# Adding the bias of B on TensorE instead of in VectorE's drive instruction

## The chip, the cores and the metric

The kernel runs on one core of one Trainium2 chip. The metric is device time in microseconds (us) of one execution; lower is better. The kernel before takes 645.9 us, the median of three runs between 644.82 and 645.93.

## The reference

One layer of a selective state-space block followed by a feed-forward block, in fp32, over 32 sequences of 256 tokens with 128 features. Cut to what matters here:

```
u  = silu(conv3(layernorm(x)))
BC = u @ W_bc + b_bc ;  B, C = split(BC)          # 16 states each
dt = softplus((u @ W_dt + b_dt) @ W_dtp + b_dtp)
h[t,d,n] = exp(A[d,n]*dt[t,d]) * h[t-1,d,n] + B[t,n]*x[t,d]*dt[t,d]
y[t,d]   = sum_n C[t,n]*h[t,d,n] + D[d]*x[t,d]    # x here is the normalised input
x2 = x + y ;  out = x2 + ffn(layernorm(x2))
```

B carries a bias, `b_bc[:16]`, that is not zero. The term B·x·dt is called the drive below.

## The kernel before

The 8192 tokens are worked in 16 chunks of 512. All five engines run a written-out program of steps; in a step a chunk stands in one of six stages (front, coefficients, scan, back, feed-forward, tail), so six chunks are in flight. Inside a step each engine walks 16 slots, and tables (`PE_AT`, `ACT_AT`, `DVE_AT`, `POOL_AT`) say after which slot it does the work of the other stages. Nothing reorders at run time: each engine's queue runs in the order written, with semaphore waits.

The scan holds 128 features x 16 states as 16 blocks of 128 partitions. A block k of group n = k // 4 takes:

- TensorE fills a PSUM bank with B of four states spread over the partitions (`fill_B`, L846): one fp32 matmul per four blocks, two banks in turn.
- ScalarE makes the decays exp(A·dt) (L482), up to eight blocks ahead.
- VectorE makes the drive (L677), two blocks at a time: (B + bias) times dt·x, where the bias is a column of constants, one value per partition; B comes from PSUM, dt·x from SBUF (`rep`, spread by DMA), the result goes to PSUM. Then it runs the scan of each of the two blocks (L686).
- GpSimd multiplies two finished blocks at a time by C (`gated`, L438, 128x1024), and TensorE sums over the states (L853).

Around the scan, VectorE also takes the statistics of three normalisations (L697 to L705, and L753 to L761 for the third), the residual (L737), the drive's inputs (L727, L729) and the result (L770). GpSimd, in its own order, does a front normalisation (L376 to L386), the back one (L393 to L403), the tail's (L410) and a constant for the result (L416): in a step it first raises the front variance to a power (L376, which needs VectorE's L705), then pairs 0 and 1 of `gated`, then the front's z (L386) and the constant, then pairs 2 to 7 with the rest between.

TensorE's slot 8 transposes z, slot 9 fills B for the last group and transposes the finished y of the chunk before (all transposes are L878); VectorE's L737 reads that transpose. At the start SP issues the loads of constants, of the first two chunks of x (L292) and of one row `b2r`.

The lines that the change touches are the drive:

```
v.scalar_tensor_tensor(driven[drive_bank(k)][:, :], B_ps[n % 2][:, :], col("bB")[:, n:n + 1],
                       rep[:, m.base % 2, k % GROUPS, 1], ALU.add, ALU.mult).then_inc(s_driven, 1)
```

and the fill, a single matmul with `start=True, stop=True`.

Of the kernel before, what the change touches and what calls it, by code (L numbers as in the profile page):

```python
# [30 lines left out]
P = 128  # L31
# [47 lines left out]
COLS = {}  # L79
_at = 0  # L80
for _name, _n in (("conv", 3), ("bC", 1), ("bdtp", 1), ("D", 1), ("g1", 1), ("lb1", 1),
                  ("b1", HC), ("g2", HC), ("lb2", HC), ("Alog", BLOCKS), ("bB", SUB),
                  ("wBC", 2 * NSTATE), ("w1T", HID), ("w2T", HID)):
    COLS[_name] = (_at, _n)
    _at += _n
# [36 lines left out]
def preln_ssm_ffn(nc, x, cols, dt_rows, b2_row, out, n_chunks):  # L122
# [11 lines left out]
    with ctx:  # L134

        consts = sb("consts", [P, NCOLS])
        dtw = sb("dtw", [8, 2 * P + 1])
        b2r = sb("b2r", [1, P])
        ident = sb("ident", [P, P])
        ones = sb("ones", [P, P])  # L140
        avg = sb("avg", [P, P])
# [84 lines left out]
        s_crow, s_cstored, s_c = sem("C_ready"), sem("C_stored"), sem("C_spread")  # L226
        s_dt, s_dtx = sem("dt_ready"), sem("dtx_ready")
        s_bps = sem("B_psum")
        s_decay, s_driven, s_state = sem("decay_ready"), sem("driven_ready"), sem("state_ready")
        s_gated, s_sum, s_skip = sem("gated_ready"), sem("quad_summed"), sem("skip_term")  # L230
        s_y, s_ytps, s_x2 = sem("y_ready"), sem("yT_psum"), sem("x2_ready")
# [52 lines left out]
        @block.sync  # L284
        def _(sp):
            for q in (0, 1):
                sp.sem_inc(s_out[q], 16)

            def load_front(h):
                q = h.base % 2  # L290
                wait(sp, s_z, h.times(1, -1))
                sp.dma_start(xf[:, q], chunk(x_v, h)).then_inc(s_xf[q], 16)  # L292

            sp.dma_start(consts[:, 0:FIRST_COLS], cols[:, 0:FIRST_COLS]).then_inc(s_consts, 16)
            load_front(Item(0))
            sp.dma_start(dtw[:, :], dt_rows).then_inc(s_consts, 16)
            sp.dma_start(consts[:, FIRST_COLS:], cols[:, FIRST_COLS:]).then_inc(s_weights, 16)
            sp.dma_start(b2r[:, :], b2_row).then_inc(s_weights, 16)

            def store(h):  # L300
                wait(sp, s_res, h.times(1, 1))
                sp.dma_start(chunk(out_v, h), ob[:, h.base % 2]).then_inc(s_out[h.base % 2], 16)

            def step(s):
                h = s + COEF
                qh = h.base % 2

                def store_C():
                    wait(sp, s_gated, h.times(PAIRS, -PAIRS))
                    wait(sp, s_crow, h.times(1, 1))  # L310
                    sp.dma_start(c_dram[qh], c_rows[:, :]).then_inc(s_cstored, 16)

                def spread_C():
                    wait(sp, s_cstored, h.times(16, 16))
                    rows = c_dram[qh].rearrange("(n m) t -> n (m t)", n=GROUPS)
                    sp.dma_start(C_rep[:, qh].rearrange("p m t -> p (m t)"),
                                 rows.unsqueeze(0).broadcast_to([REP, GROUPS, SUB * CHUNK])).then_inc(s_c, 16)

                def spread_dt():
                    wait(sp, s_state, h.times(BLOCKS, -BLOCKS))  # L320
                    wait(sp, s_dtx, h.times(1, 1))
                    for g in range(GROUPS):
                        rows = drive_in[REP * g:REP * g + REP].rearrange("p a t -> p (a t)")
                        sp.dma_start(rep[:, qh, g].rearrange("p a t -> p (a t)"),
                                     rows.unsqueeze(1).broadcast_to([REP, GROUPS, 2 * CHUNK])
                                     ).then_inc(s_rep[qh], 16)

                if live(s, FRONT) and not at_start(s, -FRONT):
                    load_front(s + FRONT)
                if live(s, COEF):  # L330
                    spread_dt()
                    store_C()
                    spread_C()
                if live(s, SCAN):
                    wait(sp, s_x2, s.times(1, 0))
                    sp.dma_start(xb[:, :, :], chunk(x_v, s)).then_inc(s_xb, 16)
                if live(s, TAIL - 1):
                    store(s + (TAIL - 1))

            steps(step, sp)  # L340
            store(Item(LAST))
            for q in (0, 1):
                sp.wait_ge(s_out[q], 16 + 16 * (n_chunks // 2))
# [3 lines left out]
        def _(pool):  # L347
            g = nc.gpsimd
            g.memset(ident[:, :], 0.0)
            g.memset(gather[:, :], 1.0)  # L350
            g.memset(ones[:, :], 1.0)
            g.memset(minus_half[:, :], -0.5)
            g.memset(pick_sum[:, :, :], 0.0)
# [2 lines left out]
            for n in range(2):  # L356
                g.memset(pick_sum[:, n, 16 * n:16 * n + 16], 1.0)
            g.affine_select(out=ident[:, :], in_=ident[:, :], compare_op=ALU.not_equal, fill=1.0,
                            base=0, pattern=[[-1, P]], channel_multiplier=1).then_inc(s_pool, 1)

            def gather_matrix():

# [5 lines left out]
            def step(s):  # L368
# [58 lines left out]
                for pair in range(PAIRS):  # L427
                    if pair == at["z"] and live(s, FRONT):
                        norm_ready()
                    if pair == at["zz"] and live(s, BACK):  # L430
                        back_ready()
                    if live(s, SCAN):
                        wait(pool, s_state, s.times(BLOCKS, 2 * pair + 2))
                        if pair % 2 == 0:
                            wait(pool, s_sum, s.times(ROUNDS_I, pair // 2 + 1 - 4))
                        if pair == 0:
                            wait(pool, s_c, s.times(16, 16))
                        g.tensor_tensor(  # L438
                            gated[:, pair // 2, 2 * (pair % 2):2 * (pair % 2) + 2, :],
                            state[:, pair % 4, :, :],  # L440
                            C_rep[:, q, pair // 2, :].unsqueeze(1).broadcast_to([P, 2, CHUNK]),
                            ALU.mult).then_inc(s_gated, 1)
                    if pair == at["z"] and live(s, FRONT):
                        norm_z()
                    if pair == at["zz"] and live(s, BACK):
                        back_zz()
                    if pair == at["residual_const"] and live(s, TAIL):
                        residual_const()
                    if pair == at["rstd_back"] and live(s, BACK):
                        rstd_back()  # L450
                    if pair == at["rstd_tail"] and live(s, TAIL):
                        rstd_tail()
# [5 lines left out]
        def _(act):  # L458
# [11 lines left out]
            def step(s):  # L470
# [79 lines left out]
                for k in range(BLOCKS):  # L550
# [19 lines left out]
                        pre_ln()  # L570
                    if k == at["C"] and live(s, COEF):
                        copy_C()
                    if k == at["square1"] and live(s, TAIL):
                        square(1)
                    if k == at["y"] and live(s, BACK):
# [23 lines left out]
        def _(dve):  # L599
# [65 lines left out]
            def step(s):  # L665
# [4 lines left out]
                def drive_block(m, k):  # L670
                    n = k // GROUPS
                    wait(dve, s_state, m.times(BLOCKS, k + 1 - DRIVE_BANKS))
                    if k % GROUPS == 0:
                        wait(dve, s_bps, m.times(SUB, n + 1))
                    if k == 0:
                        wait(dve, s_rep[m.base % 2], m.halves(16 * GROUPS, 16 * GROUPS))
                    v.scalar_tensor_tensor(driven[drive_bank(k)][:, :], B_ps[n % 2][:, :], col("bB")[:, n:n + 1],  # L677
                                           rep[:, m.base % 2, k % GROUPS, 1],
                                           ALU.add, ALU.mult).then_inc(s_driven, 1)

                def scan_block(k):
                    wait(dve, s_decay, s.times(BLOCKS, k + 1))
# [133 lines left out]
        def _(pe):  # L816
# [11 lines left out]
            def constant_products():  # L828
                pe.wait_ge(s_dve, SETUP_GAINS)
                for c in range(HC):  # L830
                    mm(y_ps[:, 4 + c:5 + c], wq[:, 0, c * P:(c + 1) * P], col("lb1"), start=True, stop=True)
                for c in range(HC):
                    mm(y_ps[:, P:2 * P], avg[:, :], w2g[:, c], start=(c == 0), stop=(c == HC - 1))
                for c in range(HC):
                    mm(y_ps[:, 2 * P:3 * P], lb2m[:, c], wq[:, 1, c * P:(c + 1) * P], start=(c == 0), stop=False)
                mm(y_ps[:, 2 * P:3 * P], ones[0:1, :], b2r[:, :], start=False, stop=True).then_inc(s_pe, 1)

            def step(s):
                q = s.base % 2
# [3 lines left out]
                def fill_B(m, n):  # L843
                    wait(pe, s_u, m.times(1, 1))
                    wait(pe, s_driven, m.times(BLOCKS, GROUPS * n - GROUPS))
                    mm(B_ps[n % 2][:, :], w_B[:, n].rearrange("p c n -> p (c n)"), u[:, m.base % 2],  # L846
                       start=True, stop=True).then_inc(s_bps, 1)

                def sum_quad(m, i):

# [124 lines left out]
                for k in range(BLOCKS):  # L975
# [13 lines left out]
                    for n in range(1, SUB):  # L989
                        if k == GROUPS * n - 3 and live(s, SCAN):  # L990
                            fill_B(s, n)
                    if k == BLOCKS - 3 and live(s, COEF):
                        fill_B(h_c, 0)
                    for c in range(HC):
# [77 lines left out]
```

## Time and profile before

| | |
|---|---|
| median of 3 runs | 645.9 us (644.82 to 645.93) |
| profiled execution: its own time | 644.27 us |
| profiled execution: span of the program | 642.5 us |
| VectorE (DVE) busy | 585.9 us, 91% |
| TensorE (PE) busy | 479.2 us, 75% |
| GpSimd (POOL) busy | 431.3 us, 67% |
| ScalarE (ACT) busy | 398.7 us, 62% |
| scans L686 on VectorE | 256, 301.6 us |
| drives L677 on VectorE | 256, 179.0 us |
| mean granted TensorE clock | 0.877 of full speed |

"Busy" is the union of the recorded spans on an engine. Two neighbouring instructions of VectorE overlap in the record by some 0.1 us; so what an instruction costs its engine is the distance to the next start, not its own duration. The profile page cuts the span into slices; apart from the first 45 us and the last 40 us VectorE is busy in nearly all of it.

### The profile page before, as it was taken

The numbers are of one execution on the slowest core, as the hardware profiler recorded it, in microseconds if no ns is written. First come the engines' busy times: TensorE is split into PE (matmuls) and PEld (weight loads), VectorE is DVE, ScalarE is ACT, GpSimd is POOL, SyncE is SP. The second block draws the span as 40 slices with busy tenths as digits, with TensorE's granted clock in tenths as the row PEclk, the third lists the DMA queues.
The fourth block names the chain that finished last, engine by engine and source line by source line (L and its number), as shares of the span: only waits on it lengthen the run. The fifth ranks groups of instructions, "written<-read, shape, count | busy, mean of one in ns | idle before, by whom it ended". The sixth has DMA issues, their size and how long they took to land. (4 is left out here: it accounts for less than half of the span.)

```text
span 642.5 us, 7528 instructions
## 1 busy us (share of the span) xinstructions
PE 479.2 (75%) x1696; PEld 172.7 (27%) x1696; DVE 585.9 (91%) x1076; ACT 398.7 (62%) x579; POOL 431.3 (67%) x367
## 2 busy tenths in 40 slices
PE   3816566678777988776877787787778897686795
PEld 2402121222323332222223232322223232222232
DVE  6439999999999999999999999999999999999721
ACT  2564746485767758594857758485857758465353
POOL 3208577776868686977868686978868686676731
PEclk9866877688999888898899988788889879788999
DMA  2456272636345270726355370816354361711001
GB/s 68 67 147 135 97 142 90 133 99 129 103 89 159 38 210 4 174 69 132 114 98 149 48 199 9 176 61 133 114 108 139 59 172 13 185 35 34 16 17 33
DMA packets 37702, 64.24 MB, mean 100 GB/s; under 512 B 2473, under 2 KB 27058, under 8 KB 35634
## 3 DMA queue, kind: packets, MB, share of 16 engines
q1 hardware_dynamic: 37682, 64.02, 42.5%
q8 instruction: 7, 0.11, 0.1%
q14 instruction: 13, 0.11, 0.0%
HBM read 25.74 MB, written 4.72 MB: 47 GB/s over the span
## 5 line engine op out<-in xcount | busy, mean ns | idle before, releaser
L438 POOL TENSOR_TENSOR gated<-state,C_rep 128x1024 f32<-128x1024 f32 x128 | 300.4, 2361 | 63.3 <-DVE state L686 62.9
L686 DVE TENSOR_TENSOR_SCAN state<-decay,driven 128x512 f32<-128x512 f32 x256 | 301.6, 1207 | 0.3 <-issue 0.3
L482 ACT ACTIVATE decay<-rep,neg_a 128x510 f32<-128x510 f32 x256 | 175.4, 713 | 50.3 <-DVE state L686 43.9
L677 DVE SCALAR_TENSOR_TENSOR driven<-B_ps,consts,rep 128x512 f32<-128x512 f32 x256 | 179.0, 745 | 13.4 <-DMA rep<-drive_in 13.4
L846 PE MATMUL B_ps<-u,w_B 128*128 128x512 f32 x128 | 87.7, 773 | 39.4 <-DVE driven L677 39.4
L853 PE MATMUL y_ps<-gated,gather 128*32 128x512 f32 x512 | 82.1, 719 | 42.5 <-POOL gated L438 42.5
L376 POOL TENSOR_TENSOR rstd_f<-mom_f,minus_half 128x4 f32<-128x4 f32 x16 | 16.1, 1008 | 116.3 <-DVE mom_f L705 116.3
L904 PE MATMUL side<-zzT,w1g 128*128 128x512 f32 x128 | 70.8, 662 | 13.0 <-DVE x L737 6.5
L924 PE MATMUL side<-hid,w2c 128*128 128x512 f32 x128 | 62.0, 608 | 0.0
L531 ACT ACTIVATE hid<-side,bias 128x512 f32<-128x512 f32 x64 | 41.4, 686 | 20.8 <-PE side L904 20.2
L884 PE MATMUL side<-zT,diag_conv 128*128 128x512 f32 x96 | 51.8, 660 | 1.4 <-ACT zT L514 1.4
L846 PEld LDWEIGHTS B_ps<-u,w_B 128*128 128x128 f32 x128 | 26.1, 242 | 85.5 <-issue 68.2
L514 ACT COPY zT<-side 128x512 f32<-128x512 f32 x16 | 9.4, 586 | 61.1 <-PE side L878 54.2
L878 PE MATMUL side<-ident,zz 128*128 128x128 f32 x64 | 12.5, 328 | 43.1 <-POOL zz L403 43.1
L525 ACT ACT_TABLE_LOAD x16 | 20.5, 1283 | 29.0 <-PE side L884 28.9
L904 PEld LDWEIGHTS side<-zzT,w1g 128*128 128x128 f32 x128 | 23.4, 203 | 54.3 <-issue 24.8
L853 PEld LDWEIGHTS y_ps<-gated,gather 128*32 128x32 f32 x512 | 10.7, 114 | 89.2 <-POOL gated L438 61.2
L924 PEld LDWEIGHTS side<-hid,w2c 128*128 128x128 f32 x128 | 23.8, 197 | 36.5 <-issue 36.5
L536 ACT ACTIVATE hid_sq<-hid 128x1024 f32<-128x1024 f32 x32 | 33.0, 1042 | 0.0
L386 POOL TENSOR_SCALAR z<-xf,rstd_f,shift_f 128x128 f32<-128x128 f32 x64 | 28.6, 461 | 0.2
L403 POOL TENSOR_SCALAR zz<-x,rstd_b,shift_b 128x128 f32<-128x128 f32 x64 | 27.8, 450 | 0.1
L770 DVE SCALAR_TENSOR_TENSOR ob<-side,rstd_t,x2c 128x128 f32<-128x128 f32 x64 | 17.7, 341 | 9.2 <-PE side L878 8.0
(114 smaller groups left out, 580.1 us busy)
## 6 DMA issues: line engine op xcount, KB each, us to landing
rep<-drive_in SPq DMA_DIRECT2D x64, 512.0 KB, 8.4
C_rep<-c_dram SPq DMA_DIRECT2D x16, 1024.0 KB, 5.6
xf<-x SPq DMA_DIRECT2D x16, 256.0 KB, 5.6
xb<-x SPq DMA_DIRECT2D x16, 256.0 KB, 5.7
out<-ob SPq DMA_DIRECT2D x16, 256.0 KB, 5.6
consts<-cols SPq DMA_DIRECT2D x1, 512.0 KB
c_dram<-c_rows SPq DMA_DIRECT2D x16, 32.0 KB, 6.4
consts<-cols SPq DMA_DIRECT2D x1, 36.0 KB
```

What stands on the lines that cost most here:

```text
L386: last = g.tensor_scalar(z[:, n], xf[:, h_n.base % 2, n], rstd_f[:, n:n + 1], shift_f[:, n:n + 1], ALU.mult, ALU.add)
L438: g.tensor_tensor(gated[:, pair // 2, 2 * (pair % 2):2 * (pair % 2) + 2, :], state[:, pair % 4, :, :], C_rep[:, q, pair // 2, :].unsqueeze ...
L482: a.activation(starts(decay[:, k % DECAYS]), starts(rep[:, m.base % 2, k % GROUPS, 0]), ACT.Exp, scale=neg_a[:, k:k + 1]).then_inc(s_decay, 1)
L531: a.activation(hid[:, c], side[HIDDEN_BANK[c]][:, :], ACT.Gelu, bias=bias1[:, c:c + 1]).then_inc(s_gelu, 1)
L536: a.activation(hid_sq[:, 2 * n:2 * n + 2], hid[:, 2 * n:2 * n + 2], ACT.Square).then_inc(s_sq, 1)
L677: v.scalar_tensor_tensor(driven[drive_bank(k)][:, :], B_ps[n % 2][:, :], col("bB")[:, n:n + 1], rep[:, m.base % 2, k % GROUPS, 1], ALU.add ...
L686: v.tensor_tensor_scan(state[:, (k // 2) % 4, k % 2], decay[:, k % DECAYS], driven[drive_bank(k)][:, :], 0.0, ALU.mult, ALU.add).then_inc( ...
L846: mm(B_ps[n % 2][:, :], w_B[:, n].rearrange("p c n -> p (c n)"), u[:, m.base % 2], start=True, stop=True).then_inc(s_bps, 1)
L853: last = mm(y_ps[32 * j:32 * j + 32, :], gather[:, :], gated[:, i, j], start=False, stop=(i == ROUNDS_I - 1), skip_group_check=True)
L884: ins = mm(side[1][:, :].rearrange("p (b t) -> p b t", b=NB), diag_conv[:, n], zT[:, h_f.base % 2, :, n:n + SEQ], start=(n == 0), stop=(n ...
L904: mm(side[HIDDEN_BANK[c]][:, :], w1g[:, c * P:(c + 1) * P], zzT[:, :], start=True, stop=True).then_inc(s_hid, 1)
L924: ins = mm(side[0][:, :], w2c[:, c], hid[:, c], start=(c == 0), stop=(c == HC - 1))
```

## The change

The bias moves from VectorE's drive to TensorE's fill. At the start GpSimd splits the 16 bias values into three bf16 parts that add up to them in fp32 (five small instructions), SP sends the three rows to three partitions (three DMAs), and ScalarE spreads them to a 3x512 bf16 matrix. Each fill then has a second matmul, bf16, with 3 rows of contraction: that matrix against rows of ones, accumulated onto the first. The drive becomes a `tensor_tensor` product without a bias operand. The bias travels in the row `b2r`, and the column `bB` of the constants is gone.

```
-                    v.scalar_tensor_tensor(driven[drive_bank(k)][:, :], B_ps[n % 2][:, :], col("bB")[:, n:n + 1],
-                                           rep[:, m.base % 2, k % GROUPS, 1],
-                                           ALU.add, ALU.mult).then_inc(s_driven, 1)
+                    v.tensor_tensor(driven[drive_bank(k)][:, :], B_ps[n % 2][:, :], rep[:, m.base % 2, k % GROUPS, 1],
+                                    ALU.mult).then_inc(s_driven, 1)
...
                     mm(B_ps[n % 2][:, :], w_B[:, n].rearrange("p c n -> p (c n)"), u[:, m.base % 2],
-                       start=True, stop=True).then_inc(s_bps, 1)
+                       start=True, stop=False)
+                    mm(B_ps[n % 2][:, :], bias_B[:, n].rearrange("p c n -> p (c n)"), ones_B[:, :],
+                       start=False, stop=True).then_inc(s_bps, 1)
...
+            g.memset(ones_B[:, :], 1.0)
...
+            def bias_split():
+
+                b = b2r[:, P:]
+                pool.wait_ge(s_weights, 32)
+                g.tensor_copy(bias_parts[:, 0], b).then_inc(s_bparts, 1)
+                pool.wait_ge(s_bparts, 1)
+                g.tensor_tensor(bias_rest[:, 0], b, bias_parts[:, 0], ALU.subtract).then_inc(s_bparts, 1)
...
+                g.tensor_copy(bias_parts[:, 2], bias_rest[:, 1]).then_inc(s_bparts, 1)
...
+                    if pair == at["z"] and at_start(s, -FRONT):
+                        bias_split()
...
+                if at_start(s, -FRONT):
+                    sp.wait_ge(s_bparts, 5)
+                    for n in range(3):
+                        sp.dma_start(bias_rows[n:n + 1, :], bias_parts[:, n]).then_inc(s_brows, 16)
                 if live(s, FRONT) and not at_start(s, -FRONT):
                     load_front(s + FRONT)
...
+                    if k == 4 and at_start(s, 1 - FRONT):
+                        act.wait_ge(s_brows, 48)
+                        a.copy(bias_B[:, :, :, :], bias_rows[:, :].rearrange("p (n m) -> p m n", n=GROUPS)
+                               .unsqueeze(2).broadcast_to([3, SUB, REP, GROUPS])).then_inc(s_act, 1)
```

On TensorE, in the last written-out step before the loop, the place around the fill of the last group stood so before (z and y_sb are the two transposes' sources, B_ps the bank of B):

```order
L878 MATMUL side<-ident,z 128x128 [waits sums_ready,z_ready]
L878 MATMUL side<-ident,z 128x128 x3
L846 MATMUL B_ps<-u,w_B 128x512 [waits driven_ready,u_ready]
L878 MATMUL side<-ident,y_sb 128x128 [waits gelu_ready,y_ready]
L878 MATMUL side<-ident,y_sb 128x128 x3
```

and now:

```order
L910 MATMUL side<-ident,z 128x128 [waits sums_ready,z_ready]
L910 MATMUL side<-ident,z 128x128 x3
L876 MATMUL B_ps<-u,w_B 128x512 [waits driven_ready,u_ready]
L878 MATMUL B_ps<-ones_B,bias_B 128x512
L910 MATMUL side<-ident,y_sb 128x128 [waits gelu_ready,y_ready]
L910 MATMUL side<-ident,y_sb 128x128 x3
```

The new matmul stands between the fill and the transposes of y; the same happens behind each of the 64 fills.

SP's queue began so (L292 is the load of a chunk of x, L298 that of the row `b2r`):

```order
L292 DMA xf<-x 128x4x128
L296 DMA dtw<-dt_rows 8x257
L297 DMA consts<-cols 128x1024
L298 DMA b2r<-b_row 1x128
L292 DMA xf<-x 128x4x128
L324 DMA rep<-drive_in 128x1x1024 [waits dtx_ready]
```

and begins now so (L298 is the load of x, L304 that of the row):

```order
L298 DMA xf<-x 128x4x128
L302 DMA dtw<-dt_rows 8x257
L303 DMA consts<-cols 128x1024
L304 DMA b2r<-b_row 1x144
L337 DMA bias_rows<-bias_parts 1x16x1 [waits bias_parts]
L337 DMA bias_rows<-bias_parts 1x16x1 x2
L298 DMA xf<-x 128x4x128
L330 DMA rep<-drive_in 128x1x1024 [waits dtx_ready]
```

The load of the second chunk now stands behind a wait for GpSimd and three small DMAs.

## Rows read from the trace of the kernel before

**Rows 1.** Busy time by stretch: the steady part; us, busy (count) per engine, clock, DMA
```profile
178.00:538.00 360.00, 289.63 (x1047) 104.69 (x1045) 357.98 (x652) 246.82 (x361) 268.31 (x221) 0.90 0.47 110
```

**Rows 2.** VectorE's groups by form: busy us, mean ns | idle before
```profile
L677 DVE SCALAR_TENSOR_TENSOR driven<-B_ps,consts,rep 128x512 f32<-128x512 f32 x256 | 179.0, 745 | 13.4 <-DMA rep<-drive_in 13.4
L770 DVE SCALAR_TENSOR_TENSOR ob<-side,rstd_t,x2c 128x128 f32<-128x128 f32 x64 | 17.7, 341 | 9.2 <-PE side L878 8.0 <-POOL rstd_t L410 1.2
L661 DVE TENSOR_TENSOR w2c<-w2g,y_ps 128x128 f32<-128x128 f32 x4 | 0.9, 282 | 0.0
L624 DVE COPY w_pre<-y_ps 128x128 f32<-128x128 f32 x1 | 0.3, 283 | 0.0
```

**Rows 3.** VectorE in order of time: start us, length us, line, operation
```profile
24.65 0.88 DVE L661 TENSOR_TENSOR w2c<-w2g,y_ps 128x128 f32<-128x128 f32 x4
...
316.35 1.39 DVE L677 SCALAR_TENSOR_TENSOR driven<-B_ps,consts,rep 128x512 f32<-128x512 f32 x2
317.65 2.32 DVE L686 TENSOR_TENSOR_SCAN state<-decay,driven 128x512 f32<-128x512 f32 x2
...
326.51 0.69 DVE L729 TENSOR_TENSOR drive_in<-drive_in,zT 128x512 f32<-128x512 f32 x1
327.12 1.41 DVE L677 SCALAR_TENSOR_TENSOR driven<-B_ps,consts,rep 128x512 f32<-128x512 f32 x2
```

**Rows 4.** GpSimd in order of time, one step and the pair before
```profile
307.85 2.35 POOL L438 TENSOR_TENSOR gated<-state,C_rep 128x1024 f32<-128x1024 f32 x1 [1.46 <-DVE state L686]
...
328.77 1.01 POOL L376 TENSOR_TENSOR rstd_f<-mom_f,minus_half 128x4 f32<-128x4 f32 x1 [6.08 <-DVE mom_f L705]
...
337.67 4.69 POOL L438 TENSOR_TENSOR gated<-state,C_rep 128x1024 f32<-128x1024 f32 x2
```

**Rows 5.** VectorE beside those, in order of time
```profile
309.23 1.00 DVE L755 SCALAR_TENSOR_TENSOR mom_t<-mom_t 128x4 f32<-128x4 f32 x1
...
328.44 0.15 DVE L705 SCALAR_TENSOR_TENSOR mom_f<-mom_f 128x4 f32<-128x4 f32 x1
...
340.25 0.67 DVE L737 TENSOR_TENSOR x<-xb,side 128x512 f32<-128x512 f32 x1
...
341.86 0.52 DVE L697 TENSOR_TENSOR mom_b<-stats_b 128x4 f32<-128x4 f32 x1
```

**Rows 6.** Line 697 with the back statistics: duration ns min/median/max, first and last start
```profile
L697 DVE TENSOR_TENSOR mom_b<-stats_b x16: 165/370/531, 94.4 to 611.7; 128x4 f32<-128x4 f32 x16
```

**Rows 7.** TensorE and VectorE at two y transposes; last row: a stretch, TensorE busy, clock
```profile
301.48 1.91 PE L846 MATMUL B_ps<-u,w_B 128*128 128x512 f32 x2
303.18 0.82 PE L878 MATMUL side<-ident,y_sb 128*128 128x128 f32 x4
304.39 0.67 DVE L737 TENSOR_TENSOR x<-xb,side 128x512 f32<-128x512 f32 x1
...
411.13 1.06 PE L878 MATMUL side<-ident,y_sb 128*128 128x128 f32 x4
412.32 0.69 DVE L737 TENSOR_TENSOR x<-xb,side 128x512 f32<-128x512 f32 x1
...
413.95 0.26 DVE L697 TENSOR_TENSOR mom_b<-stats_b 128x4 f32<-128x4 f32 x1
...
300.50:304.10 3.60, 3.53 (x11) 0.56 0.87 180
```

**Rows 8.** The start, all engines in order of time
```profile
3.11 0.37 SPq L292 DMA_DIRECT2D xf<-x  x1
...
9.74 1.74 POOL L386 TENSOR_SCALAR z<-xf,rstd_f,shift_f 128x128 f32<-128x128 f32 x4
...
19.11 0.87 DVE L719 BATCH_NORM_STATS2 stats_f<-xf 128x6 f32<-128x128 f32 x4
...
22.56 0.78 DVE L727 TENSOR_TENSOR drive_in<-relu_pre,ln_pre 128x512 f32<-128x512 f32 x1 [1.68 <-ACT ln_pre L497]
```

**Rows 9.** The loads of x: count, KB each, median us from issue to landing
```profile
xf<-x SPq DMA_DIRECT2D x16, 256.0 KB, 5.6
```

More of the change, by code:

```diff
@@ L81 @@
 for _name, _n in (("conv", 3), ("bC", 1), ("bdtp", 1), ("D", 1), ("g1", 1), ("lb1", 1),
-                  ("b1", HC), ("g2", HC), ("lb2", HC), ("Alog", BLOCKS), ("bB", SUB),
+                  ("b1", HC), ("g2", HC), ("lb2", HC), ("Alog", BLOCKS),
                   ("wBC", 2 * NSTATE), ("w1T", HID), ("w2T", HID)):
@@ L137, in preln_ssm_ffn @@
         dtw = sb("dtw", [8, 2 * P + 1])
-        b2r = sb("b2r", [1, P])
+        b2r = sb("b2r", [1, P + NSTATE])
+        bias_parts = sb("bias_parts", [1, 3, NSTATE], BF16)
+        bias_rest = sb("bias_rest", [1, 2, NSTATE])
+        bias_rows = sb("bias_rows", [3, NSTATE], BF16)
+        bias_B = sb("bias_B", [3, SUB, REP, GROUPS], BF16)
+        ones_B = sb("ones_B", [3, CHUNK], BF16)
         ident = sb("ident", [P, P])
@@ L228, in preln_ssm_ffn @@
         s_bps = sem("B_psum")
+        s_bparts, s_brows = sem("bias_parts"), sem("bias_rows")
         s_decay, s_driven, s_state = sem("decay_ready"), sem("driven_ready"), sem("state_ready")
@@ L359, in _ @@
                             base=0, pattern=[[-1, P]], channel_multiplier=1).then_inc(s_pool, 1)
+            def bias_split():
[4 more added lines that the diff above has]
+                g.tensor_tensor(bias_rest[:, 0], b, bias_parts[:, 0], ALU.subtract).then_inc(s_bparts, 1)
+                pool.wait_ge(s_bparts, 2)
+                g.tensor_copy(bias_parts[:, 1], bias_rest[:, 0]).then_inc(s_bparts, 1)
+                pool.wait_ge(s_bparts, 3)
+                g.tensor_tensor(bias_rest[:, 1], bias_rest[:, 0], bias_parts[:, 1], ALU.subtract).then_inc(s_bparts, 1)
+                pool.wait_ge(s_bparts, 4)
+                g.tensor_copy(bias_parts[:, 2], bias_rest[:, 1]).then_inc(s_bparts, 1)
             def gather_matrix():
@@ L835, in constant_products @@
                     mm(y_ps[:, 2 * P:3 * P], lb2m[:, c], wq[:, 1, c * P:(c + 1) * P], start=(c == 0), stop=False)
-                mm(y_ps[:, 2 * P:3 * P], ones[0:1, :], b2r[:, :], start=False, stop=True).then_inc(s_pe, 1)
+                mm(y_ps[:, 2 * P:3 * P], ones[0:1, :], b2r[:, 0:P], start=False, stop=True).then_inc(s_pe, 1)
             def step(s):
@@ L991, in step @@
                             fill_B(s, n)
+                    if k == BLOCKS - 3 and at_start(s, 1 - FRONT):
+                        pe.wait_ge(s_act, 4)
                     if k == BLOCKS - 3 and live(s, COEF):
@@ L1048 @@
         "bC": np.concatenate([b_bc[NSTATE:], np.zeros(P - NSTATE, b_bc.dtype)])[:, None],
-        "bB": np.broadcast_to(b_bc[:NSTATE].reshape(1, GROUPS, SUB), (REP, GROUPS, SUB)).reshape(P, SUB),
         "bdtp": f("attn_b_dtp")[:, None], "D": f("attn_Dcoeff")[:, None],
@@ L1062 @@
             [f("attn_W_dt").T, f("attn_W_dtp"), f("attn_b_dt")[:, None]], axis=1)),
-        "b2_row": np.ascontiguousarray(f("ffn_b2")[None, :]),
+        "b2_row": np.ascontiguousarray(np.concatenate([f("ffn_b2"), b_bc[:NSTATE]])[None, :]),
     }
```

## The prediction

> **What bounds the kernel now.** I read the busy time by stretch first, then VectorE's groups by form, then the order of time on VectorE and GpSimd side by side, then TensorE. In the steady part VectorE is busy 357.98 of 360.00 us, GpSimd only 268.31 and TensorE some 290 [rows 1]. So each nanosecond off VectorE looks like a gain, and the change takes work from its second largest group: 256 drives [rows 2]. But "busy" hides a wait. L697 works on 128x4 elements and lasts 165 ns where nothing is in its way, yet up to 531 [rows 6]; L755, as small, lasts 1.00 us at 309.23 [rows 5]. Both end where a `gated` of GpSimd ends: L755 at 309.23 + 1.00 = 310.23, the product at 307.85 + 2.35 = 310.20; L697 at 342.38, the product at 337.67 + 4.69 = 342.36 [rows 4, 5]. These two read all their inputs from SBUF, as GpSimd's product does, and stand still until it is done. L737, with one input in PSUM, runs 0.67 us inside the same product and isn't stretched [rows 4, 5]. So VectorE's busy time has two places per step where it really waits for GpSimd.
>
> The first of them in a step, L697, hangs on a chain that doesn't contain drives: VectorE's L705 at 328.44 releases L376 at 328.77 after 6.08 us of idling; then pairs 0 and 1 of the product, z, the constant, and pairs 2 and 3 to 342.36 [rows 4, 5]. Of these 13.6 us four pairs take 2 × 4.69 and L376 1.01 [rows 4], z 1.74 [rows 8]; the 1.5 left go to the constant and the shift, so there is no gap to speak of. From L705 to the end of L697 are 13.9 us set by GpSimd, and three pairs of drives lie in them.
>
> **What a drive costs and what it will cost.** Two drives go from 316.35 to the scan at 317.65: 1.30, so 0.65 each [rows 3]. A product of the same size without a per-partition operand is L729: from its start to the next, 327.12 − 326.51 = 0.61 [rows 3]. It reads two SBUF inputs; one with PSUM among them is only there at 128 columns: four L661 take 0.88, the last alone 0.282, so (0.88 − 0.28) / 3 = 0.20 a piece [rows 2, 3]. The 384 more columns cost 745 − 341 = 404 ns between L677 and L770, both with a per-partition operand [rows 2]: 0.20 + 0.40 = 0.60. I take 0.605 and a saving of 0.045 us a drive. Bounds: at 128 columns the durations differ by 341 − 282 = 59 ns between with and without the operand [rows 2], so at most 0.06; at least 0.03, since L729's distance of 0.61 is known to 10 ns and the next instruction's kind may shift its start. A loss I exclude: no operand is added to the drive.
>
> The Trainium skill, "VectorE: DVE Perf Modes", section "The TRN2 errata — SBUF-src ops pay a fixed extra latency per instruction", speaks against this: its table gives an instruction that reads PSUM 120 cycles plus one per element at 0.96 GHz, whatever the opcode, an estimate of 658 ns at 512 columns, before and after alike. By it the sum's first term would be nothing; L661 with its 0.20 doesn't follow it (it would give 258 ns), though L661 has PSUM as its second input, the drive as its first.
>
> **How much of it reaches the end.** All 256 drives would give 11.5 us. In a steady step the three pairs between L705 and L697 are swallowed: VectorE comes to L697 earlier and waits longer for the same end of the product. The next product is released by the scan that follows L697 (L438 at 307.85, released by L686 [rows 4]), and L755 waits for its end again: the pair between is swallowed too. Left are the pairs 12 to 15 of a chunk and 0 to 3 of the next, up to the next L705: 8 drives of 16. Stretched L697 like that are eleven of its sixteen, chunks 3 to 13 (the median of 370 against 165 [rows 6]). In the other five chunks I count 14 drives of 16, all but the pair ahead of a small operation that waits for the product. Sum: 11 × 8 + 5 × 14 = 158 drives × 0.045 = 7.1 us.
>
> **What TensorE pays.** 64 matmuls of 512 columns in bf16. None is in the trace. An fp32 matmul of that size is recorded as two; the pair takes 303.18 − 301.48 = 1.70 us, 0.85 each, in a stretch whose granted clock is 0.56, close to the lower of its two levels, 1.2 GHz [rows 7]. Ends: a y transpose of 128 columns, 1.06 / 4 = 0.27 [rows 7], rounded to 0.25; and one whole fp32 half with some of its weight load, 0.95. I take 0.45, half of one such half at the low clock, since the nearest row is one of its size and bf16 is one pass less; 64 × 0.45 = 29 us, of TensorE's some 70 idle in the steady part's 360 [rows 1].
>
> It matters in one place. The new matmul stands between the last fill and the y transposes, and these release L737. At 304 the transposes end at 304.00 and L737 starts at 304.39: 0.39 spare, plus what L697 waits anyway. At 411 they end at 412.19 and L737 starts at 412.32: nothing spare, and L697 at 413.95 is 0.26 long, 0.10 of wait [rows 6, 7]. There 0.45 − 0.10 = 0.35 us goes through to the end. Two steps stand like this one, a third gives some 0.1, the others have spare and wait enough: 0.8. In chunks 1 and 2, where L697 doesn't wait, L737 with 0.4 spare and VectorE some 0.27 early is 0.3 late each: 0.6. Together 1.4 us.
>
> **The start.** SP's load of the second chunk, issued at 3.11 before, moves behind GpSimd's split. z ends at 11.48 [rows 8]. The five operations on 16 elements take, as an estimate, 0.3 us each, and at most the 1.01 of L376 [rows 4]: 13.0, at most 16.5. Three DMA issues and the load's own, 0.37 each [rows 8], and 5.6 us to land [rows 9] give 20.1, at most 23.6. Its reader L719 starts at 19.11, and what follows on VectorE, L727, waits 1.68 us for ScalarE [rows 8], so up to 20.8 nothing is late. I take nothing, at most 2.8 us. ScalarE's spreading and GpSimd's memset lie in the start's waits, and the first fill has the 13.4 us for which the first drive waits for `rep` [rows 2] before its reader. SP's later loads wait for VectorE as before.
>
> **Sum.** 7.1 − 1.4 = 5.7 us. The profiled execution took 644.27 (span 642.5), so 638.6; the median lies 1.6 above that execution, so 640.2 is what I predict.
>
> **Rivals.**
> 1. The waits swallow nothing (L697 and L755 shrink with the step, because GpSimd starts earlier too). All 256 drives count: 11.5, less 1.4: 635.8 on the median's scale; at 0.06 a drive, 632. Against it: L376 is released by VectorE only, and GpSimd has no gap from there to L697. 10%.
> 2. The first PSUM input sets a drive's price, not the operand: nothing gained, 0.8 lost at L737: 646.7. The rule of the Trainium skill named above says the same. Against it: L624, a copy from PSUM with no operand, lasts 283 ns at 128 columns like L661, not 341 like L770 [rows 2]. 7%.
> 3. Slower: TensorE between z and L737. If a bf16 matmul behind an fp32 one costs as much as a whole fp32 fill at the low clock with a load, 2.0 us, then L697 is late by 1.9 us where nothing is spare, by 1.4 at 304 (0.39 spare and some 0.25 of wait), say 1.3 on average over the eleven steps, 14 in all, and 1.9 in chunks 1 and 2, 4 more: 645.9 + 18 − 7 = 657. It decides from about 1.2 us a matmul. For it: the spare is gone in some steps already; against it: 512 columns of half the passes. 5%.
> 4. The new product is held by GpSimd as L755 is. It has one SBUF input only, as L737 and as the drive now; half of 256 drives waiting 1.2 us would give about 800. 2%.
>
> **Chances and range.** My forecast, saving 0.03 to 0.06 on about half of the drives, 76%: from 158 × 0.06 − 0.3 = 9.2 (636.7) to 158 × 0.03 − 4.7 at 0.95 a matmul, nothing (645.9). With rival 1 ahead of it, the range is 635.0 to 645.5; outside lie most of rivals 2 to 4 and the far end of rival 1. A measurement tells 0.2%, 1.3 us, from no change. Faster by that: 72 of the 76 and rival 1, 82%. Within it: 4, and most of rival 2, 10%. Slower: the rest, 8%.
>
> **What would show it.** In the profile after: a drive of some 0.69 us and 1.21 for two up to the scan; L697 longer than now, by up to 0.27 in the eleven steps, L755 by 0.09; L737 with short waits for TensorE; a step shorter by some 0.36 us, not 0.7. Wrong would be: L697 and L755 as long as now with steps 0.7 shorter (rival 1), two drives still 1.30 (rival 2), L737 waiting over 0.5 in most steps (rival 3), drives of over a microsecond (rival 4), a first drive that starts later than before (the start).

## The result, and the profile after

The changed kernel takes 636.03 us, the median of four runs (635.26 to 638.09), against 645.36 before: 9.3 us less between the medians. The ratio on record is 0.9868, 95% interval 0.9853 to 0.9884; times 645.4 that is 8.5 us less, between 7.5 and 9.5, so the 9.3 of the medians lies near its upper end. The forecast was 640.2 in a range of 635.0 to 645.5. The way and the range held; the gain was larger than the 5.7 us forecast. The profiled execution is the longest of the four, 638.09 with a span of 636.3; what made it so is told below.

VectorE's groups by form, after (columns as in [rows 2]): busy us, mean ns | idle before.

```profile
L716 DVE TENSOR_TENSOR_SCAN state<-decay,driven 128x512 f32<-128x512 f32 x256 | 301.4, 1205 | 0.3 <-issue 0.3
L708 DVE TENSOR_TENSOR driven<-B_ps,rep 128x512 f32<-128x512 f32 x256 | 163.4, 684 | 13.1 <-DMA rep<-drive_in 13.1
L785 DVE SCALAR_TENSOR_TENSOR mom_t<-mom_t 128x4 f32<-128x4 f32 x16 | 14.8, 923 | 0.1
L767 DVE TENSOR_TENSOR x<-xb,side 128x512 f32<-128x512 f32 x16 | 10.8, 676 | 10.6 <-PE side L910 10.6
```

The drive (L708, before L677) lasts 684 ns against 745 [rows 2]: 61 ns less. The scan is as it was. L785, L755 before, is one of the two small operations that stand behind GpSimd, and it has grown. L767 is the residual, L737 before, and it waits for TensorE's transposes.

One step of VectorE after, in order of time (start us, length us), with what [rows 3] and [rows 5] show of before:

```profile
441.20 1.27 DVE L708 TENSOR_TENSOR driven<-B_ps,rep 128x512 f32<-128x512 f32 x2
442.38 1.21 DVE L716 TENSOR_TENSOR_SCAN state<-decay,driven 128x512 f32<-128x512 f32 x1
443.51 0.66 DVE L767 TENSOR_TENSOR x<-xb,side 128x512 f32<-128x512 f32 x1
444.20 0.87 DVE L772 BATCH_NORM_STATS2 stats_b<-x 128x6 f32<-128x128 f32 x4
445.11 0.79 DVE L727 TENSOR_TENSOR mom_b<-stats_b 128x4 f32<-128x4 f32 x1
...
447.41 1.28 DVE L708 TENSOR_TENSOR driven<-B_ps,rep 128x512 f32<-128x512 f32 x2
448.60 1.11 DVE L785 SCALAR_TENSOR_TENSOR mom_t<-mom_t 128x4 f32<-128x4 f32 x1
449.64 0.15 DVE L735 SCALAR_TENSOR_TENSOR mom_b<-mom_b 128x4 f32<-128x4 f32 x1
```

and GpSimd beside it, as [rows 4]:

```profile
432.29 1.01 POOL L401 TENSOR_TENSOR rstd_f<-mom_f,minus_half 128x4 f32<-128x4 f32 x1 [5.51 <-DVE mom_f L735]
...
433.62 4.67 POOL L463 TENSOR_TENSOR gated<-state,C_rep 128x1024 f32<-128x1024 f32 x2
438.27 1.74 POOL L411 TENSOR_SCALAR z<-xf,rstd_f,shift_f 128x128 f32<-128x128 f32 x4
439.97 1.27 POOL L441 TENSOR_TENSOR x2c<-x,const_row 128x512 f32<-128x512 f32 x1
441.20 4.68 POOL L463 TENSOR_TENSOR gated<-state,C_rep 128x1024 f32<-128x1024 f32 x2
447.34 2.35 POOL L463 TENSOR_TENSOR gated<-state,C_rep 128x1024 f32<-128x1024 f32 x1 [1.47 <-DVE state L716]
```

Two drives now take 442.38 − 441.20 = 1.18 us, 0.59 each, against 0.65 [rows 3]. GpSimd's chain from L401 to the end of its fourth product is 445.88 − 432.29 = 13.59 us, the 13.6 of [rows 4]: it has not become shorter, and L727 ends with it, at 445.90. L785 ends at 449.71 with the product that ends at 449.69, and lasts 1.11 us where it lasted 1.00 [rows 5]: the 0.12 that its pair of drives saved. The Trainium skill, "SBUF — State Buffer", section "Who interferes with whom", says that a VectorE instruction with two SBUF inputs contends with a GpSimd instruction that reads SBUF, since its second input comes through a shared read interface, and that one with at most one SBUF input, outside the 2-port modes, doesn't. The trace agrees: L727 and L785 stand to within 0.02 us of the product's end, L767 with an input in PSUM takes its 0.66 inside it.

The L727 shown is one that nothing made late: it is stretched to 0.79 to 0.89 us in four of the eleven steps, against 0.42, 0.42, 0.43 and 0.27 in the same places before. In the other seven L767 came 0.35 to 1.18 us late from TensorE and L727 is 0.17 to 0.43 long.

From the first scan of a chunk to that of the next, ten steady steps in a row took 35.85 to 35.98 us before and take 35.38 to 35.60 now, but for two of 36.04 and 35.88 in which L767 came 1.18 and 1.00 us late. One such step, first scan to first scan, before:

```profile
430.03 1.21 DVE L686 TENSOR_TENSOR_SCAN state<-decay,driven 128x512 f32<-128x512 f32 x1
...
465.90 1.22 DVE L686 TENSOR_TENSOR_SCAN state<-decay,driven 128x512 f32<-128x512 f32 x1
```

and after (the first row is the residual that came 1.18 us late, in an earlier step):

```profile
195.41 0.69 DVE L767 TENSOR_TENSOR x<-xb,side 128x512 f32<-128x512 f32 x1 [1.18 <-PE side L910]
...
425.97 1.21 DVE L716 TENSOR_TENSOR_SCAN state<-decay,driven 128x512 f32<-128x512 f32 x1
...
461.35 1.22 DVE L716 TENSOR_TENSOR_SCAN state<-decay,driven 128x512 f32<-128x512 f32 x1
```

That is 35.87 us before and 35.38 after. The new matmul in the trace, by source line (duration ns min/median/max; then the transposes of y around it at two places, and the granted clock, behind the busy time, in two stretches):

```profile
L878 PE MATMUL B_ps<-ones_B,bias_B x64: 384/385/603, 29.9 to 579.3; 3*128 3x512 bf16 x64
```

```profile
191.79 1.92 PE L876 MATMUL B_ps<-u,w_B 128*128 128x512 f32 x2
193.64 0.60 PE L878 MATMUL B_ps<-ones_B,bias_B 3*128 3x512 bf16 x1
194.17 1.11 PE L910 MATMUL side<-ident,y_sb 128*128 128x128 f32 x4
...
298.60 1.02 PE L876 MATMUL B_ps<-u,w_B 128*128 128x512 f32 x2
299.56 0.39 PE L878 MATMUL B_ps<-ones_B,bias_B 3*128 3x512 bf16 x1
299.87 0.66 PE L910 MATMUL side<-ident,y_sb 128*128 128x128 f32 x4
...
190.00:195.50 5.50, 4.77 (x16) 0.51 0.76 163
297.00:302.00 5.00, 4.34 (x23) 1.00 0.89 199
```

At the upper clock level (2.4 GHz, granted 1.00) the matmul holds TensorE for 0.31 us, at the lower (1.2 GHz, granted 0.51) for 0.53. The fill in front of it takes 0.96 or 1.85. So the level alone moves the fill by 0.89 us, more than the new matmul takes at either.

The start, as [rows 8]: the split ran from 11.47 to 13.51, the three rows were sent from 13.54, the load of x was issued at 15.47, and L749 (L719 before) read it at 19.14 without a wait.

```profile
11.47 0.19 POOL L376 CAST bias_parts<-b2r 1x16 bf16<-1x16 f32 x1
...
12.86 0.65 POOL L384 CAST bias_parts<-bias_rest 1x16 bf16<-1x16 f32 x1
...
13.54 1.89 SPq L337 DMA_DIRECT2D bias_rows<-bias_parts  x3
15.47 0.58 SPq L298 DMA_DIRECT2D xf<-x  x1
19.14 0.87 DVE L749 BATCH_NORM_STATS2 stats_f<-xf 128x6 f32<-128x128 f32 x4
```

### The profile page after: what moved, and what is told of

The parts are those of the page before. It is cut to its first block and busy times, and to the rows that moved or that the text cites. A ratio compares the mean times of both kernels' runs of the same rounds, so it can differ in the third digit from the quotient of the medians.

```text
span 636.3 us, 7667 instructions
## 1 busy us (share of the span) xinstructions
PE 490.6 (77%) x1760; PEld 167.2 (26%) x1760; DVE 573.0 (90%) x1076; ACT 398.1 (63%) x580; POOL 433.1 (68%) x373
## 5 line engine op out<-in xcount | busy, mean ns | idle before, releaser
L708 DVE TENSOR_TENSOR driven<-B_ps,rep 128x512 f32<-128x512 f32 x256 | 163.4, 684 | 13.1 <-DMA rep<-drive_in 13.1
L876 PE MATMUL B_ps<-u,w_B 128*128 128x512 f32 x128 | 83.6, 741 | 34.8 <-DVE driven L708 34.8
L885 PE MATMUL y_ps<-gated,gather 128*32 128x512 f32 x512 | 78.9, 691 | 34.8 <-POOL gated L463 34.8
L401 POOL TENSOR_TENSOR rstd_f<-mom_f,minus_half 128x4 f32<-128x4 f32 x16 | 16.1, 1009 | 109.0 <-DVE mom_f L735 109.0
L956 PE MATMUL side<-hid,w2c 128*128 128x512 f32 x128 | 64.5, 629 | 0.0
L916 PE MATMUL side<-zT,diag_conv 128*128 128x512 f32 x96 | 49.7, 638 | 1.4 <-ACT zT L541 1.4
L876 PEld LDWEIGHTS B_ps<-u,w_B 128*128 128x128 f32 x128 | 24.5, 227 | 78.5 <-issue 65.8
L956 PEld LDWEIGHTS side<-hid,w2c 128*128 128x128 f32 x128 | 22.4, 194 | 31.7 <-issue 31.7
L878 PE MATMUL B_ps<-ones_B,bias_B 3*128 3x512 bf16 x64 | 26.9, 421 | 0.0
```

What stands on the lines that cost most here:

```text
L708: v.tensor_tensor(driven[drive_bank(k)][:, :], B_ps[n % 2][:, :], rep[:, m.base % 2, k % GROUPS, 1], ALU.mult).then_inc(s_driven, 1)
L885: last = mm(y_ps[32 * j:32 * j + 32, :], gather[:, :], gated[:, i, j], start=False, stop=(i == ROUNDS_I - 1), skip_group_check=True)
L916: ins = mm(side[1][:, :].rearrange("p (b t) -> p b t", b=NB), diag_conv[:, n], zT[:, h_f.base % 2, :, n:n + SEQ], start=(n == 0), stop=(n ...
L956: ins = mm(side[0][:, :], w2c[:, c], hid[:, c], start=(c == 0), stop=(c == HC - 1))
```

## The experiments

All are edits of the changed kernel, but for the ninth. Ratios are to the kernel before, with the 95% interval.

**1. The matmul taken away** (the bias of B is then left out of the result).

```
-                       start=True, stop=False)
-                    mm(B_ps[n % 2][:, :], bias_B[:, n].rearrange("p c n -> p (c n)"), ones_B[:, :],
-                       start=False, stop=True).then_inc(s_bps, 1)
+                       start=True, stop=True).then_inc(s_bps, 1)
```

> The changed kernel without the 64 bf16 matmuls; the bias of B is left out of the result. Theory (the product saves 60 ns a drive, and the new matmul costs 1 to 3 us by making L767, the residual, late): 634.5 us, 633.0 to 635.5, and L767 waits for TensorE under 2 us in all before the last chunk. Rival (TensorE pays nothing, the matmuls lie in its idle time): 636.0, within 0.5.

Measured: 635.41 us, ratio 0.9856 (0.9838 to 0.9874), beside 0.9868 (0.9853 to 0.9884) with the matmul. That is 0.6 us, inside both intervals: by the medians the rival is nearer than the theory's 1 to 3 us. The two profiled executions are further apart: from the first scan to the end of the span this one takes 593.5 us, that of the changed kernel, the longest of its four, 595.6. The waits did go as expected: L767 waited 5.4 us in all, 4.6 of them in the last chunk,

```profile
DVE x L767 <- PE side L908: 5.4, 3, 4.6
```

against 10.6 after the change, 5.2 of them in the last chunk. In their place L727 stood longer: by source line (duration ns min/median/max), its median is 704 ns where the changed kernel's is 167. First the row of the run, then that of the changed kernel:

```profile
L727 DVE TENSOR_TENSOR mom_b<-stats_b x16: 165/704/926, 92.7 to 602.3; 128x4 f32<-128x4 f32 x16
```

```profile
L727 DVE TENSOR_TENSOR mom_b<-stats_b x16: 165/167/887, 93.4 to 605.3; 128x4 f32<-128x4 f32 x16
```

**2. The operation or its operand.**

```
-                    v.tensor_tensor(driven[drive_bank(k)][:, :], B_ps[n % 2][:, :], rep[:, m.base % 2, k % GROUPS, 1],
-                                    ALU.mult).then_inc(s_driven, 1)
+                    v.scalar_tensor_tensor(driven[drive_bank(k)][:, :], B_ps[n % 2][:, :], 0.0,
+                                           rep[:, m.base % 2, k % GROUPS, 1],
+                                           ALU.add, ALU.mult).then_inc(s_driven, 1)
```

> The changed kernel with the drive as scalar_tensor_tensor again, but with the immediate 0.0 in place of the per-partition column. Theory A (the operand costs the time, not the operation): two drives 1.18 us up to the scan, 636 us, 635 to 637. Theory B (the operation costs it): two drives 1.30 us, about 645 us.

Measured: 636.77 us, 0.987 (0.9844 to 0.9896). Theory A: two drives take 1.18 us up to the scan (309.23 to 310.41). The group of the drive, by form:

```profile
L708 DVE SCALAR_TENSOR_TENSOR driven<-B_ps,rep 128x512 f32<-128x512 f32 x256 | 163.3, 683 | 13.3 <-DMA rep<-drive_in 13.3
```

The same operation with an immediate costs what the product costs. What was dear is the per-partition column.

**3. The column back, the matmul kept.** As in the second, with `zero_col[:, 0:1]`, a column of zeros, in place of `0.0`.

> The changed kernel, its bias matmuls kept, with the drive as scalar_tensor_tensor with a per-partition column of zeros. Two drives 1.30 us as before the change. Theory (TensorE's matmul makes L737's successor late): 646.8 us, 646.0 to 648.0, that is 1.4 over the kernel before. Rival (TensorE pays nothing): 645.4, as before.

Measured: 645.54 us, 1.0003 (0.9994 to 1.0012). The drive is back at its old length, and the kernel at its old time with 64 more matmuls in it:

```profile
L710 DVE SCALAR_TENSOR_TENSOR driven<-B_ps,zero_col,rep 128x512 f32<-128x512 f32 x256 | 178.8, 743 | 12.6 <-DMA rep<-drive_in 12.6
```

So beside this slower drive the matmuls cost between nothing and 0.8 us (the interval's end), not 1.4; and the whole of the gain is the column.

**4. The last fill behind the transposes of y.**

```
-                    for n in range(1, SUB):
+                    for n in range(1, SUB - 1):
                         if k == GROUPS * n - 3 and live(s, SCAN):
                             fill_B(s, n)
...
                         transpose_y()
+                    if k == GROUPS * (SUB - 1) - 3 and live(s, SCAN):
+                        fill_B(s, SUB - 1)
```

> The changed kernel with the last group's fill and its bias matmul moved behind the y transposes on TensorE, which have over 8 us to their reader. Theory (the fill and the new matmul stand between z and the residual): L767's waits for TensorE before the last chunk fall from 5.4 us to under 1, 634.0 us, 633.0 to 635.5. Rival (those waits only take the place of L727's wait for GpSimd): 636.0, within 0.5.

Measured: 635.89 us, 0.9851 (0.9837 to 0.9864), not to be told from the change's 0.9868. Half of the theory held: L767 no longer waits before the last chunk. But the median did not fall with it, for the wait went to L727:

```profile
DVE x L767 <- PE side L910: 4.6, 1, 4.6
```

```profile
L727 DVE TENSOR_TENSOR mom_b<-stats_b x16: 164/784/884, 93.9 to 603.2; 128x4 f32<-128x4 f32 x16
```

Ten steady steps in a row are now 35.36 to 35.48 us, with none of 36: with L767 on time, L727's end is set by GpSimd. The five executions lie between 635.09 and 635.89; the changed kernel's four between 635.26 and 638.09.

**5 and 6. The slow drive in one half of the blocks.** The column of zeros for blocks 4 to 11 (fifth), or for the others (sixth):

```
+                    if 4 <= k < 12:        # sixth: if not 4 <= k < 12
+                        v.scalar_tensor_tensor(driven[drive_bank(k)][:, :], B_ps[n % 2][:, :], zero_col[:, 0:1],
+                                               rep[:, m.base % 2, k % GROUPS, 1],
+                                               ALU.add, ALU.mult).then_inc(s_driven, 1)
+                    else:
...
```

> The changed kernel with the slower drive (scalar_tensor_tensor with a column of zeros, 0.65 us) for blocks 4 to 11 of each chunk, the product for the rest: 128 slow drives, all between L735 and the two waits for GpSimd. Theory (what is saved there is swallowed by L727 and L785): only the five chunks without the wait pay, some 30 drives x 0.06: 637.8 us, 636.0 to 639.0, and the steady step stays at 35.4 us while L727 shrinks by about 0.35. Rival (the waits swallow nothing): 128 x 0.06 = 7.6 more, 643.6.

> The same with the slower drive for blocks 0 to 3 and 12 to 15, also 128 of 256. Theory: all of it reaches the end, 128 x 0.06 = 7.6: 643.6 us, 642.5 to 645.0, the steady step 35.9. Rival (the waits swallow nothing, place doesn't matter): as the run before it, and both 639.8 if half of the 7.6 goes elsewhere.

Measured: 638.65 us, 0.9909 (0.9893 to 0.9925), and 644.27, 0.9986 (0.9978 to 0.9995). The same 128 slow drives cost 2.6 us in one place and 8.2 in the other. In the fifth the steady steps stay at 35.4 to 35.6 and L727's place (here L734) has a median of 338 ns; in the sixth they are 35.9 to 36.0, but for one of 36.60 in which L767 (there L774) came 1.24 us late. This is the swallowing, shown: a drive between the front L735 and L785 is worth nothing in a steady step.

**7. L785 out of the product's way.** It and the back L735 move behind scan 10, L788 and L791 with them.

```
-                        if place == 2 * at["residual"] + 2 + n and live(s, BACK):
+                        if place == 2 * at["residual"] + 2 + n + n // 2 and live(s, BACK):
...
-                        if place == 2 * at["tail_stats"] + 2 + n and live(s, TAIL):
+                        if place == 2 * at["tail_stats"] + (3, 4, 4)[n] and live(s, TAIL):
```

> The changed kernel with L785 and the back L735 moved on VectorE from ahead of scan 10 to behind it (and the two small operations after L785 accordingly). Theory (L785 only waits for GpSimd's product, which ends while scan 10 runs): its 1.1 us become 0.2, thirteen steps gain about 0.9 each: 624 us, 622 to 628. Rival (the wait only moves to the next such operation): 636, within 1.

Measured: 623.78 us, 0.9676 (0.9662 to 0.969). As the theory said. By source line:

```profile
L785 DVE SCALAR_TENSOR_TENSOR mom_t<-mom_t x16: 124/132/164, 162.9 to 616.1; 128x4 f32<-128x4 f32 x16
```

**8. Three moves together**: those of 4 and 7, and

```
-                        if place == 2 * at["norm_stats"] + 2 + n and live(s, FRONT):
+                        if place == 2 * at["norm_stats"] + 2 + min(n, 1) and live(s, FRONT):
```

> The changed kernel with three moves: that of e7, the late fill of e4, and the front L735 moved ahead of the dt products (L757, L759), so that GpSimd's step starts some 2.5 us earlier. Theory (L727's wait hangs on the chain from the front L735 through GpSimd): L727 is back at 0.17 us, eleven steps gain another 0.7: 617 us, 613 to 621. Rival (GpSimd collides with L757 and L759 instead, or the chain doesn't hang on L735): no better than e7, 624.

Measured: 617.17 us, 0.9562 (0.9549 to 0.9576). L727 waits nowhere, and VectorE is busy 357.72 of 360.00 us again, now with work:

```profile
L727 DVE TENSOR_TENSOR mom_b<-stats_b x16: 165/165/167, 94.1 to 584.4; 128x4 f32<-128x4 f32 x16
```

```profile
178.00:538.00 360.00, 297.83 (x1130) 99.53 (x1123) 357.72 (x675) 257.47 (x374) 285.60 (x227) 0.96 0.51 118
```

GpSimd now starts at the front L735 ahead of the dt products and has a gap before its fifth product:

```profile
313.52 1.33 POOL L401 TENSOR_TENSOR rstd_f<-mom_f,minus_half 128x4 f32<-128x4 f32 x1 [3.18 <-DVE mom_f L735]
...
330.41 2.37 POOL L463 TENSOR_TENSOR gated<-state,C_rep 128x1024 f32<-128x1024 f32 x1 [2.21 <-DVE state L716]
```

**9. The kernel before with the three moves of 8.** The same edits on the old drive.

> The kernel before the change (drive with the column, no bias matmul) with the three moves of e8. Theory (the change takes 59.5 ns from each of 256 drives, and without the two waits for GpSimd all of it reaches the end): 15.2 us above e8's 617.2, 632.4, 631.0 to 634.0. Rival (the change is worth its 9.3 us wherever the waits are): 626.5.

Measured: 631.45 us, 0.9789 (0.9772 to 0.9807). The change is worth 631.45 − 617.17 = 14.3 us here, not 9.3. A steady step is 34.98 against 34.01: 0.97 us, which over 16 drives is 61 ns each. The swallowed 5 us come back when the two waits are gone. Of the 15.2 expected 0.9 is missing; in the profiled executions it lies ahead of the first scan, which starts at 39.80 us here and at 40.74 in the eighth. From there to the end of the span they take 589.9 and 574.7, 15.2 apart.

**10. The eighth without the late fill.**

> As e8 without the late fill, so that the last group's fill and the new matmul stand ahead of the y transposes again. Theory (with L727's wait gone nothing covers a late L767): some 2 us more than e8, 619.2, 618.0 to 622.0, with L767 waiting for TensorE in several steps. Rival (the late fill is worth nothing here either): 617.2, within 0.6.

Measured: 616.91 us, 0.9563 (0.9543 to 0.9582): the rival. The theory fell: with the front L735 earlier, z and so the transposes are earlier as well. In the step shown z ends at 321.42, 4.90 us before L767 starts; after the change it is 440.01 and 443.51, 3.50. L767 waits for TensorE only in the last chunk:

```profile
319.68 1.74 POOL L411 TENSOR_SCALAR z<-xf,rstd_f,shift_f 128x128 f32<-128x128 f32 x4
...
326.32 0.66 DVE L767 TENSOR_TENSOR x<-xb,side 128x512 f32<-128x512 f32 x1
```

```profile
DVE x L767 <- PE side L910: 4.6, 1, 4.6
```

The late fill is worth nothing in the median of either kernel. This tenth is the version to keep: two moves of small operations on VectorE beside the change, 28 us below the kernel before.

## Why the prediction was right, and where a size was off

**What bounds the kernel: right.** VectorE's busy time held waits for GpSimd, at L697 and L755 (L727 and L785 after). Runs 5 to 8 show both: the same slow drives cost 2.6 us between the waits and 8.2 outside, and when the waits went, 12.3 us went with L785 (636.03 − 623.78) and 6.6 more with L727 (623.78 − 617.17; the late fill, by run 10, has no part in it). Rival 1 (the waits swallow nothing) would have given 15 us for the change and equal times for runs 5 and 6. The signs named beforehand came with the larger saving a drive: two drives 1.18 us, L785 longer by 0.12, L727 by some 0.37 where L767 is on time, a step shorter by 0.49. L767 waited over 0.5 us in four of the eleven steps, not in most.

**The cost of a drive: right in kind, too small.** The step that failed in size is the term 0.045 us a drive. Measured are 0.65 − 0.59 = 0.06, the upper bound taken from L661 and L770 at 128 columns [rows 2], where one input lay in PSUM and one in SBUF, as the drive's do. The value taken leaned on L729, which reads both inputs from SBUF: its 0.61 to the next start [rows 3] was no stand-in for 0.59. The nearest row by size was not the nearest by operands. With 0.06 the first term is 158 × 0.06 = 9.5, where 7.1 was put; that is 2.4 of the 3.6 us by which the gain was larger than the 5.7 forecast, and the 1.2 left are near the 1.4 of TensorE's term. Rival 2, a price by the PSUM input, is out by run 2, where PSUM stayed and the column went: 683 ns. So the Trainium skill's table in "VectorE: DVE Perf Modes" ("The TRN2 errata — SBUF-src ops pay a fixed extra latency per instruction") differs here from the measurement: the 658 ns estimated from its row for PSUM inputs (a column for results that go to SBUF; the drive's go to PSUM) are near the 0.65 of the drive with a column, and the drive without one, with the same PSUM input, holds the engine for 0.59.

**TensorE's price: the matmul about right, its cost too large for the median.** The matmul was put at 0.45 us; it holds TensorE for 0.31 or 0.53, and is recorded as one matmul where the fp32 fill is two. The 1.4 us counted for a late residual don't show in the medians: runs 1 and 3 give 0.6 and 0.1, neither clear of noise. (Of the 1.4, 0.6 was for a VectorE that comes early, which it doesn't in run 3; that run tests the other 0.8, and its interval ends there.)

In single executions the cost is there, and larger. From the first scan to the end of the span the profiled executions of the changed kernel and of run 2 take 595.6 us, without the matmul (run 1) 593.5, with the late fill (run 4) 593.2. A late L767 first takes the place of L727's wait: where it came 0.73 late, at 408.73, the step is 35.60, and 35.48 in run 4. What is later than some 0.6 goes through: 1.18 and 1.00 late gave 36.04 and 35.88, where run 4 has 35.47 and 35.40. In these two the fill and the new matmul ran at the lower clock level (granted 0.51 in 190.0 to 195.5, 0.50 in 226.0 to 231.0). Run 2 has three such steps, 36.06, 36.06 and 35.88, with 0.50 to 0.52 granted ahead of the residual; ahead of the one at 300.42, which came on time, 1.00. So the prediction gave one price to what depends on the level that TensorE's clock has at the last fill, and that differs from one execution to the next; what sets it there stays open, and with it how often it costs 2 us and how often nothing. The kernel before has its fill in the same place, and fifteen executions of it lie between 644.06 and 646.61.

The profiled execution also started some 0.6 us later, with the first drive at 39.53 against 38.91: L757 waited 2.60 us for ScalarE, against 1.68 [rows 8], behind a convolution of 5.49 us on TensorE against 4.58. The granted clock is 1.00 there in both (13 to 19 us), so no row tells why. A later first drive was named beforehand as a sign of an error at the start. But it is not the new matmul, which first runs at 29.9; and in run 10, with the same split at the start, the first drive came at 38.46.

**How much reaches the end: right.** 158 of 256 drives was the count; 9.3 us / 0.0595 us is 156, with TensorE at nothing; the interval's 7.5 to 9.5 us are 126 to 160. The step says it more closely: 35.87 − 35.38 = 0.49 us is 8.2 drives, where 8 were counted. Run 9 confirms from the other side: with the waits gone 14.3 us, 240 drives' worth.

**The start: right.** The split took 2.0 us and the load landed before its reader.

## What to carry to other kernels

A busy engine may be waiting inside its instructions: look for small operations that are long in some places and short in others, and for the other engine's instruction that ends with them. What is saved between two such places is worth nothing until they are moved; moving two small operations past the neighbour's product gave more here than the change itself. For the price of an edit take the row whose operands lie as the edit's do (in PSUM or SBUF, with or without a per-partition column), and scale it in size, rather than the row of the right size with other operands.

## What was not expected of the hardware

The per-partition column cost VectorE 60 ns an instruction here, and not the operation: `scalar_tensor_tensor` with an immediate takes 683 ns and with a column 743, at 128x512, and the `tensor_tensor` product 684. A 3-row bf16 matmul of 512 columns holds TensorE for 0.31 us at the upper and 0.53 at the lower clock level, where the fp32 one of 128 rows takes 0.96 and 1.85.
